# Layer 1 of a graph network, edge sums and linear-attention mixer in one stage: joint square roots, reciprocals per token and head, a later LN2 scaling

## The chip, the core and the metric

One NeuronCore of a Trainium2 chip runs the whole network as one launch. The metric is the device time of one execution in microseconds (us). The kernel before was run three times; the profile is of one further execution of it.

## What is computed

Two layers of graph attention, a mixer and a mixture of experts over 3125 nodes of 256 features with 50000 edges. The change lies in layer 1, where the normed rows `xn` go through a graph attention (`L1_gnn`) and a linear-attention block (`L1_mix`), and both are added to the residual `x`:

```python
# L1_gnn: softmax over the edges of a node, 2 heads of 128
e = leaky_relu(s[src] + t[dst], 0.2)
m = segment_max(e, src); ex = exp(e - m[src])
denom = segment_sum(ex, src)
agg = segment_sum((ex / denom[src])[:, :, None] * Wh[dst], src)

# L1_mix: 8 heads of 32
q_phi = phi(x @ Wq + bq)                       # phi(x) = x + 1 if x > 0 else exp(x)
z = 1 / (einsum(q_phi, k_sum) + 1e-6)          # one value per token and head
out = einsum(q_phi, kv, z) @ Wo + bo
x = layernorm(x + out, ln1_g, ln1_b)
ff = relu(x @ W1 + b1) @ W2 + b2
x = layernorm(x + ff, ln2_g, ln2_b)

x = x + L1_gnn(xn) + L1_mix(xn)
```

## The kernel before

The program is a row of stages with a barrier of all engines between them. Two stages matter here.

**The node stage** is `layer_norm(m, "ln2", Gnn1Nodes(...))`. VectorE (DVE) takes the statistics of the residual `X`, 25 tiles of 125 nodes, and writes the normed tiles to `XN` (L276), five tiles to a turn of a loop. TensorE (PE) transposes `XN` and multiplies it with the edge layer's weights (L242); the results, after a bias (L2401), are stored to DRAM as the table `wh_dram`, 258 words per node. The four PSUM banks of the product are released by DVE (`kept`, L2395) only when all 25 tiles are normed. GpSimd (POOL) has nothing to do in this stage.

**The mixer stage** is `sums_and_mix1`. It does two things side by side, both in 25 tiles.

The *edge sums* go through the edges in sorted order, 25 tiles of 128 lanes x 16 columns. For each tile POOL issues 16 indirect DMAs (`gather`, L2622), which fetch the table row of the far end of every edge into one of four buffers `he_buf`. DVE's `logits` (L2789 to L2805) makes the running maxima, ScalarE's (ACT) `weigh` takes the exponential (L2725) and multiplies 16 columns by their weights (L2730, 32 instructions per tile), DVE's `sums` (L2813 to L2831) adds them up along the columns (15 instructions of L2827) and copies the last column to `he_last` (L2830), from which the next tile starts. SP stores the buffer (L2640), and `gather(t)` waits until the store of tile t - 4 has landed.

The *mixer* takes the nodes in 12 chunks of two tiles and one chunk of one tile (`LAST` = 12). First the keys of all tiles are summed into the tables `kv` and `ks`. Then per chunk c: queries on PE and ACT, `values` on PE (q times `kv`, and q times `ks`, a table that has the sum of a head's keys repeated for all 32 columns of that head, so that the denominators come out in full width), `attention` on DVE (L2857 to L2862: add 1e-6, reciprocal of 500 columns, product), `output` on PE, the statistics and the norm LN1 on DVE and ACT, then the feed-forward part `up`, `hidden`, `down` on PE and ACT, and LN2 with gain and shift on DVE (`after_feed_forward`, L2871 to L2876), which adds the result to `X`.

Each engine has one list of work, written out by hand, in which it goes on in order. DVE's is:

```python
for c in range(LAST):
    t = c * CT
    logits(t)
    if c >= 2:
        after_feed_forward(c - 2)
    attention(c)
    sums(t)
    spread_of(c, 0)
    logits(t + 1)
    after_attention(c)
    sums(t + 1)
    if c:
        spread_of(c - 1, 1)
```

`spread_of(c, i)` makes the variance of norm i, ACT's `root(c, i)` (L2759) its square root, and `after_attention` and `after_feed_forward` begin with a wait for that root. Square root and exponential lie in different tables of ACT, so each change between them is a table load. After the loop come the last chunk, with `logits` and `sums` of tile 24 behind most of it.

Of the kernel before, what the change touches and what calls it, by code (L numbers as in the profile page):

```python
# [20 lines left out]
P = 125  # L21
NT = N // P
D = 256
# [231 lines left out]


def layer_norm(m, tag, product=None):

    nc = m.nc
    with Stage(m):  # L260
# [4 lines left out]
        with nc.Block() as block:  # L265
# [16 lines left out]
            if product is not None:  # L282
                @block.sync
                def _(sp):
                    product.load(sp)
                    product.store(sp)

# [2045 lines left out]
class Gnn1Nodes(NodeProduct):  # L2333
# [5 lines left out]
    def __init__(self, m, s_logits):  # L2339
# [8 lines left out]
        self.row_stored = [m.sem(f"h1_stored{i}") for i in range(4)]  # L2348

    def load(self, sp):  # L2350
        io, F = self.m.io, self.F
        self.loads(sp, self.w[:, :, 0:D], io["L1_gnn_W_w"].rearrange("(k p) d -> p k d", p=128))
        self.loads(sp, self.bias[:, 0:D], io["L1_gnn_W_b"].partition_broadcast(128))
        for i in range(2):
# [4 lines left out]
    def store(self, sp):  # L2359
# [8 lines left out]
        for i in range(4):  # L2368
            sp.wait_ge(self.row_stored[i], 16 * len(range(i, NT, 4)))

# [83 lines left out]
class Mix1:  # L2454
# [5 lines left out]
    def __init__(self, m, hT):  # L2460
# [7 lines left out]
        self.norm2 = m.sb("m1_norm2", [P, 2, D])  # L2468
        self.kv = m.sb("m1_kv", [128, K2, 128])
        self.ks = m.sb("m1_ks", [128, K2, 128])  # L2470
# [21 lines left out]
    def load(self, sp):  # L2492
# [3 lines left out]
        for i, name in enumerate(("ln2_g", "ln2_b")):  # L2496
            self.loads(sp, self.norm2[:, i, :], io["L1_mix_" + name].partition_broadcast(P))
# [49 lines left out]
    def keys_vector(self, dve, between):  # L2547
# [21 lines left out]
        dve.wait_ge(self.mask_ready, 1)  # L2569
        for k in range(K2):  # L2570
            dve.tensor_tensor(self.kv[:, k, :], m.ps[4 + k][:, 0:128], self.bmask[:, :], ALU.mult)
            dve.tensor_scalar(self.ks[:, k, :], self.bmask[:, :], m.ps[4 + k][:, 128:129], None, ALU.mult)
# [5 lines left out]
def sums_and_mix1(m, ed, spread, result, last):  # L2578
# [12 lines left out]
    with Stage(m):  # L2591
# [7 lines left out]
        top = m.sb("he_top", [128, H])  # L2599
# [4 lines left out]
        y1, y2 = (m.sb(f"m1_y{i}", [P, CT, D]) for i in (1, 2))  # L2604
        st, mv, rs = ([m.sb(f"m1_{n}{i}", [P, CT] + d) for i in range(2)] for n, d in (("st", [6]), ("mv", [2]), ("rs", [])))
        rows, stored = ([m.sem(f"he_{k}{i}") for i in range(R)] for k in ("rows", "stored"))
        e_ready, e_exp, weighted, summed = (m.sem("he_" + k) for k in ("e_ready", "e_exp", "weighted", "summed"))
        names = ("q_made", "q_phi", "o_made", "o_ready", "o_made2", "var0", "std0",
                 "y_ready", "y_turned", "y_moved", "up", "acted", "f_made", "f_read", "var1", "std1")
# [4 lines left out]
        with nc.Block() as block:  # L2614
            @block.gpsimd
            def _(pool):
                def gather(t):
                    j = t % R
                    if t >= R:
                        pool.wait_ge(stored[j], 16 * (t // R))  # L2620
                    for c in range(BC):
# [24 lines left out]
            def _(pe):  # L2646
# [74 lines left out]
            def _(act):  # L2721
# [11 lines left out]
                def queries(c):  # L2733
                    w = width(c)
                    act.wait_ge(S["q_made"], c + 1)
# [379 lines left out]
```

## Time and profile before

| | |
|---|---|
| median of three runs | 3669.36 us (3667.32 to 3671.26) |
| the profiled execution, its own time | 3668.52 us |
| its span, first to last instruction | 3666.8 us |
| granted TensorE clock, mean | 0.817 |
| busy over the span: PE / DVE / ACT / POOL | 63% / 52% / 38% / 36% |
| mixer stage | about 2101 to 2738 us |

The busy shares are means over stages with quite different limits: POOL is idle in most of them and issues gathers without a pause in the mixer stage. So the change has to be read from the stage's own rows. An engine's timeline gives, for each instruction or run of like ones, its start, its length, and in brackets how long the engine sat idle before it and what ended that.

### The profile page before, as it was taken

The page shows a single profiled execution, that of the slowest core. Times are in us where ns is not written, and L with a number is a line of the kernel's source. Part 1 is how long each engine was busy: PE and PEld are TensorE (multiplying, and loading weights), DVE is VectorE, ACT ScalarE, POOL GpSimd, SP SyncE. Part 2 cuts the span into 40 slices and gives each one's busy share as a digit, 9 for nine tenths or more (in the row PEclk, how much of TensorE's full clock was granted, in tenths as well). Part 3 has the DMA queues.
Part 4 walks back from the last instruction along what each step waited for, and adds up shares of the span by engine and source line. Part 5 has one row for each costly group of instructions (what it writes and reads, how often), then busy time and mean ns, then how long its engine had stood idle before and what let it go on. Part 6 is the DMA issues. An engine that isn't in the chain of part 4 may idle for free. (4 is left out here: it accounts for less than half of the span.)

```text
span 3666.8 us, 46561 instructions
## 1 busy us (share of the span) xinstructions
PE 2294.2 (63%) x14200; PEld 1691.4 (46%) x14200; DVE 1916.0 (52%) x4517; ACT 1385.1 (38%) x3055; POOL 1328.0 (36%) x1276
## 2 busy tenths in 40 slices
PE   3477646455579995664000386777760368999996
PEld 3352233354446664442000265555550346888874
DVE  5889825477511116896658567777754531111112
ACT  3359724465321112476000126777640112222221
POOL 0000005000077777877051067777706051000033
PEclk9999978676589996898555687888875589999998
DMA  1220021200033222311230236666622124445532
GB/s 57 75 98 0 6 49 33 100 1 0 4 69 76 43 44 57 93 36 7 82 132 3 55 89 221 196 215 201 196 85 72 60 55 162 182 180 186 196 103 75
DMA packets 166244, 329.47 MB, mean 90 GB/s; under 512 B 68141, under 2 KB 126813, under 8 KB 157941
## 3 DMA queue, kind: packets, MB, share of 16 engines
q0 software_dynamic: 66656, 153.23, 14.8%
q1 hardware_dynamic: 98944, 162.06, 13.4%
q10 hardware_dynamic: 520, 12.80, 0.8%
q8 instruction: 45, 0.74, 0.1%
q14 instruction: 79, 0.64, 0.1%
HBM read 220.15 MB, written 107.51 MB: 89 GB/s over the span
## 5 line engine op out<-in xcount | busy, mean ns | idle before, releaser
L1634 POOL DMA_INDIRECT ge_near<-gat_src,s_other x512 | 530.2, 1036 | 162.5 <-issue 162.5
L2622 POOL DMA_INDIRECT he_buf<-wh_dram,s_other x400 | 392.9, 982 | 122.4 <-issue 122.4
L177 PE MATMUL bank<-ident,XN 125*128 125x125 f32 x250 | 53.5, 340 | 441.3 <-DVE XN L276 400.7
L2270 ACT ACTIVATE x_hT<-bank,x_w 128x256 f32<-128x256 f32 x256 | 121.4, 474 | 370.8 <-PE bank L2247 370.8
L177 PEld LDWEIGHTS bank<-ident,XN 125*128 125x128 f32 x250 | 41.0, 190 | 451.0 <-DVE XN L276 402.4
L2730 ACT ACTIVATE he_buf<-he_buf,he_e 128x128 f32<-128x128 f32 x800 | 236.4, 387 | 2.5
L2256 PE MATMUL bank<-x_w,x_hT 128*128 128x256 f32 x1024 | 229.4, 382 | 6.9 <-ACT x_hT L2270 6.7
L2247 PE MATMUL bank<-x_xT,x_w 128*128 128x256 f32 x1024 | 227.9, 381 | 6.9 <-DMA x_w<-in_L_ffn_packed,x_rows 6.9
L1938 DVE TENSOR_TENSOR XN<-bank,arena 125x256 f32 (+1 forms) x100 | 42.5, 425 | 334.6 <-PE bank L1911 334.6
L367 POOL DMA_INDIRECT g_near<-xt_dram,g_idx x25 | 30.4, 1217 | 514.6 <-DMA g_idx<-in_first_src 507.3
L2247 PEld LDWEIGHTS bank<-x_xT,x_w 128*128 128x128 f32 x1024 | 195.6, 191 | 34.2 <-issue 7.3
L2256 PEld LDWEIGHTS bank<-x_w,x_hT 128*128 128x128 f32 x1024 | 191.9, 190 | 39.3 <-issue 13.2
L2827 DVE SCALAR_TENSOR_TENSOR he_buf<-he_buf,he_cont 128x256 f32<-128x256 f32 x375 | 182.8, 488 | 30.4 <-ACT he_buf L2730 0.9
L1911 PE MATMUL bank<-arena 128*125 128x256 f32 x800 | 180.0, 382 | 21.6 <-ACT arena L1924 21.6
L1904 PE MATMUL bank<-XT,arena 128*128 (+1 forms) x448 | 174.9, 543 | 24.0 <-DMA arena<-in_L_ffn_b 24.0
L2209 POOL DMA_INDIRECT x_w<-in_L_ffn_packed,x_rows x32 | 30.1, 939 | 436.2 <-DVEq L2293 424.7
L1924 ACT ACTIVATE arena<-bank,arena 128x500 f32<-128x500 f32 (+1 forms) x112 | 70.9, 633 | 307.9 <-PE bank L1904 306.9
L1911 PEld LDWEIGHTS bank<-arena 128*125 128x125 f32 x800 | 147.8, 187 | 62.6 <-issue 29.6
L1203 ACT ACTIVATE s_far<-row,s_ki 128x512 f16<-128x512 f16 x256 | 157.0, 707 | 10.7 <-DVE s_nsr L1039 6.7
L1169 PE MATMUL bank<-XN 128*128 128x512 f16 (+1 forms) x488 | 118.5, 366 | 51.5 <-DVE XN L1053 51.4
L2282 DVE COPY x_xT<-bank 128x512 f32<-128x512 f32 x32 | 22.1, 691 | 227.5 <-PE bank L2237 227.5
L2291 DVE TENSOR_TENSOR x_ys<-bank,x_w 128x256 f32<-128x256 f32 x64 | 27.2, 425 | 207.7 <-PE bank L2256 207.7
(667 smaller groups left out, 6020.6 us busy)
## 6 DMA issues: line engine op xcount, KB each, us to landing
he_result<-he_buf SPq DMA_DIRECT2D x25, 2080.0 KB, 7.8
XN<-s_a_dram SPq DMA_DIRECT2D x57, 512.0 KB
x_y<-XN SPq DMA_DIRECT2D x24, 500.0 KB
x_x<-zero SPq DMA_DIRECT2D x1, 8192.0 KB, 26.8
ge_near<-gat_src,s_other POOLq DMA_INDIRECT x512
x_xs<-x_x SPq DMA_DIRECT2D x32, 256.0 KB, 8.9
x_y<-x_ys SPq DMA_DIRECT2D x32, 256.0 KB
he_buf<-wh_dram,s_other POOLq DMA_INDIRECT x400, 2.9
```

The lines of the kernel that those rows point to most:

```text
L177: last = pe.transpose(m.ps[j][:, k * P:(k + 1) * P], m.XN[:, bass.ds(t * D + k * 128, 128)], m.ident[:P, :P])
L1169: pe.matmul(near, self.oav[j % 2][:, 8 * h + c, :], self.rv[2 * (j % 2) + h][:, c, :], start=False, stop=False)
L1203: last = act.activation(self.far[:, 4 * h + c, :], self.m.row16[:, 0:self.cols], ACT.Sign, bias=bias[:, bass.ds(u * BC + 8 * h + 4 + c, 1)])
L1634: pool.indirect_dma_start(out=G[:, c, :], out_offset=None, in_=m.gat_src, in_offset=bass.IndirectOffsetOnAxis(ap=ed.other[:, c:c + 1], axis=0)
L1904: last = pe.matmul(m.ps[f % 4][:, 0:nt * P], w.w1[e][:, k, f * 128:(f + 1) * 128], m.XT[:, bass.ds(c * CH + k * N, nt * P)], start=k == 0, ...
L1911: last = pe.matmul(m.ps[4 + j % 2][:P, 0:D], self.hT[:, f, j * P:(j + 1) * P], w.w2[e][:, f, :], start=f == 0, stop=f == FC - 1)
L2247: last = pe.matmul(m.ps[f % 4][:, 0:TS], w1[j][:, k, f * 128:(f + 1) * 128], xT[j][:, k, :], start=k == 0, stop=k == K2 - 1)
L2256: last = pe.matmul(m.ps[4 + s][:, 0:D], hT[j][:, f, s * 128:(s + 1) * 128], w2[j][:, f, :], start=f == 0, stop=f == FC - 1)
L2270: act.activation(hT[j][:, f, :], m.ps[f % 4][:, 0:TS], ACT.Gelu, bias=w[j][:, OB1 + f:OB1 + f + 1]).then_inc(acted, 1)
L2622: pool.indirect_dma_start(out=buf[j][:, c, 0:HF + H], out_offset=None, in_=m.wh_dram, in_offset=bass.IndirectOffsetOnAxis(ap=ed.other[:, t ...
L2730: done = act.activation(f, f, ACT.Copy, scale=e[j][:, c, h:h + 1])
L2827: dve.scalar_tensor_tensor(v[:, c, 0:HF], v[:, c - 1, 0:HF], spread.cont[:, lo + c:lo + c + 1], v[:, c, 0:HF], ALU.mult, ALU.add)
```

## The change

- `root(c, 0)` and `root(c - 2, 1)` stand next to each other in ACT's list, behind both `weigh` of the chunk; DVE norms a chunk (`first_norm`) behind `sums(t + 1)`. DVE's two `logits` of a chunk come ahead of its two `sums`.
- `ks` has 4 columns, one per head of its half. PE makes one denominator per token and head (16 per token in two halves of 4 heads for two tiles), DVE adds 1e-6, takes the reciprocal of these and copies each over 32 columns (`reciprocals`), and PE turns the copies into the layout of the values (`z_ready`, four products with the identity). ACT copies the values from PSUM (`keep_values`), and `attention` is one product.
- LN2: `second_variance(c - 1)` writes (f - mean) * gain to one of two buffers and frees the PSUM bank; `second_norm(c - 2)` multiplies with 1/std and adds to `X`, one chunk later. The shift of LN2 is added to `X` ahead of all this, in the node stage, by POOL: five additions of 125x1280.
- `sums` takes the running sums from the last column of the buffer before, without the copy to `he_last`. In return `gather(t)` waits, beside the store of tile t - 4, for `sums(t - 3)`.
- At the end, `logits` and `sums` of tile 24 stand inside the loop's pattern, ahead of LN1 of the last chunk.

The diff, cut:

```diff
+    def beside(self, pool, normed):
+        pool.wait_ge(self.shift_loads.sem, self.shift_loads.all)
+        for t in range(0, NT, 5):
+            pool.wait_ge(normed, t + 5)
+            x = self.m.X[:, t * D:(t + 5) * D].rearrange("p (t d) -> p t d", d=D)
+            pool.tensor_tensor(x, x, self.shift[:, :].unsqueeze(1).broadcast_to((P, 5, D)), ALU.add)
...
                     if t >= R:
                         pool.wait_ge(stored[j], 16 * (t // R))
+                        pool.wait_ge(summed, t - R + 2)
...
-                    for bank, table in ((m.ps[2], x.kv), (m.ps[1], x.ks)):
+                    for j in range(tiles_of(c)):
                         for o in range(K2):
-                            pe.matmul(two(bank, w)[:, o, :], table[:, o, :], qr[:, o, 0:w], start=True, stop=False)
-                            done = pe.matmul(two(bank, w)[:, o, :], table[:, o, :], ql[:, o, 0:w], start=False, stop=True)
+                            out = m.ps[1][:P, (j * K2 + o) * 4:(j * K2 + o) * 4 + 4]
+                            pe.matmul(out, qr[:, o, j * P:(j + 1) * P], x.ks[:, o, :], start=True, stop=False)
+                            done = pe.matmul(out, ql[:, o, j * P:(j + 1) * P], x.ks[:, o, :], start=False, stop=True)
+                    done.then_inc(S["z_made"], 1)
...
+                    pe.wait_ge(S["z_ready"], c + 1)
+                    for j in range(tiles_of(c)):
+                        for o in range(K2):
+                            done = pe.matmul(two(m.ps[1], w)[:, o, j * P:(j + 1) * P],
+                                             x.per_head[:, j, o * 128:(o + 1) * 128], m.ident[:P, :P],
+                                             start=True, stop=True)
...
-                    if c >= 2:
-                        root(c - 2, 1)
+                    if c:
+                        move(c - 1)
+                    keep_values(c)
                     weigh(t)
                     if c:
                         hidden(c - 1)
-                    root(c, 0)
-                    weigh(t + 1)
-                    queries(c + 1)
+                    if c < LAST:
+                        weigh(t + 1)
+                    root(c, 0, rs[2])
+                    if c >= 2:
+                        root(c - 2, 1, rs[c % 2])
+                    if c < LAST:
+                        queries(c + 1)
...
-                for c in range(LAST):
+                for c in range(LAST + 1):
                     t = c * CT
+                    reciprocals(c)
                     logits(t)
-                    if c >= 2:
-                        after_feed_forward(c - 2)
                     attention(c)
+                    if c < LAST:
+                        logits(t + 1)
                     sums(t)
-                    spread_of(c, 0)
-                    logits(t + 1)
-                    after_attention(c)
-                    sums(t + 1)
+                    first_variance(c)
+                    if c < LAST:
+                        sums(t + 1)
+                    first_norm(c)
                     if c:
-                        spread_of(c - 1, 1)
+                        second_variance(c - 1)
+                    if c >= 2:
+                        second_norm(c - 2)
+                second_norm(LAST - 1)
+                second_variance(LAST)
+                second_norm(LAST)
```

**DVE, from the norm of a chunk to the next chunk's edge sums.** Before (`m_y` is a normed chunk, `m_room` the attention's arrays, `he_e` the edge weights):

```order
L2847 RECIPROCAL m_rs<-m_rs 125x2
L2850 TENSOR_SCALAR m_y<-bank,m_mv,m_rs 125x256 x2
L2871 TENSOR_TENSOR m_y<-m_y,m_norm 125x512
L2873 TENSOR_TENSOR m_y<-m_y,m_norm 125x512
L2876 TENSOR_TENSOR X<-m_y,X 125x512
L2857 TENSOR_SCALAR m_room<-bank 128x500
L2859 RECIPROCAL m_room<-m_room 128x500
L2861 TENSOR_TENSOR m_room<-bank,m_room 128x500
L2813 TENSOR_SCALAR he_e<-he_e,he_cont 128x2
```

and with the change (`m_recip` holds 16 reciprocals per token pair, `m_gain` the gain of LN2):

```order
L2928 SCALAR_TENSOR_TENSOR m_y<-bank,m_mv,m_gain 125x256 x2
L2935 RECIPROCAL m_rs<-m_rs 125x2
L2939 SCALAR_TENSOR_TENSOR X<-m_y,m_rs,X 125x256 x2
L2893 TENSOR_SCALAR m_recip<-bank 125x16
L2896 RECIPROCAL m_recip<-m_recip 125x16
L2899 COPY m_per_head<-m_recip 125x256 x2
L2837 TENSOR_TENSOR he_e<-he_buf,he_ke 128x32
```

The reciprocal of 500 columns is one of 16, and three passes of 512 columns over a chunk are two of 256 per tile.

**ACT, the end of the stage.** Before, from the weights of tile 23 on:

```order
L2730 ACTIVATE he_buf<-he_buf,he_e 128x128 x32
L2737 ACTIVATE m_room<-bank,m_nbq 128x125 x2
L2739 ACTIVATE m_room<-bank,m_bq 128x125 x2
L2741 ACTIVATE m_room<-m_room 128x2x125
L2759 ACT_TABLE_LOAD
L2759 ACTIVATE m_rs<-m_rs 125x2
L2747 ACTIVATE XT<-bank,m_s,m_g 128x250 x2
L2753 ACTIVATE m_room<-bank,m_b 128x250 x8
L2759 ACTIVATE m_rs<-m_rs 125x1
```

and with the change, from the queries of the last chunk on:

```order
L2777 ACTIVATE m_room<-m_room 128x2x125
L2790 ACTIVATE XT<-bank,m_s,m_g 128x250 x2
L2783 COPY m_room<-bank 128x125 x2
L2759 ACTIVATE he_e<-he_e 128x34
L2764 ACTIVATE he_buf<-he_buf,he_e 128x128 x32
L2799 ACTIVATE m_room<-bank,m_b 128x250 x8
L2805 ACT_TABLE_LOAD
L2805 ACTIVATE m_rs<-m_rs 125x1
L2805 ACTIVATE m_rs<-m_rs 125x2 x2
```

The weights of tile 24 (the 32 instructions) stand ahead of the hidden layer of chunk 11 (the 8); before they stood behind the hidden layer of chunk 12.

## Rows read from the trace of the kernel before

**Rows 1.** The waits of POOL in the mixer stage: for what, total us, times, longest.
```profile
POOL he_buf L2622 <- issue: 117.0, 384, 0.3
```

**Rows 2.** Timeline of POOL: last gather of tile 23 and of tile 24.
```profile
2646.30 0.95 POOL L2622 DMA_INDIRECT he_buf<-wh_dram,s_other  x1 [0.30 <-issue]
...
2666.94 0.94 POOL L2622 DMA_INDIRECT he_buf<-wh_dram,s_other  x1 [0.30 <-issue]
```

**Rows 3.** Line L2622, all 400 gathers.
```profile
DMA to landing us min/median/max: 2.7/2.9/8.0
```

**Rows 4.** Timeline of DVE over one chunk.
```profile
2397.23 0.23 DVE L2813 TENSOR_SCALAR he_e<-he_e,he_cont 128x2 f32<-128x2 f32 x1
...
2407.63 0.76 DVE L2837 BATCH_NORM_STATS2 m_st<-bank 125x6 f32<-125x256 f32 x2
...
2415.10 0.17 DVE L2847 RECIPROCAL m_rs<-m_rs 125x2 f32<-125x2 f32 x1 [4.06 <-ACT m_rs L2759]
...
2427.36 0.76 DVE L2837 BATCH_NORM_STATS2 m_st<-bank 125x6 f32<-125x256 f32 x2
...
2428.59 0.18 DVE L2789 TENSOR_TENSOR he_e<-he_buf,he_ke 128x32 f32<-128x32 f32 x1
...
2430.72 0.17 DVE L2847 RECIPROCAL m_rs<-m_rs 125x2 f32<-125x2 f32 x1
...
2432.07 0.69 DVE L2871 TENSOR_TENSOR m_y<-m_y,m_norm 125x512 f32<-125x512 f32 x1
...
2434.37 0.68 DVE L2857 TENSOR_SCALAR m_room<-bank 128x500 f32<-128x500 f32 x1
2435.12 3.28 DVE L2859 RECIPROCAL m_room<-m_room 128x500 f32<-128x500 f32 x1
...
2439.28 0.23 DVE L2813 TENSOR_SCALAR he_e<-he_e,he_cont 128x2 f32<-128x2 f32 x1
```

**Rows 5.** Timeline of DVE at the end: after the last sums, and the next stage's first instruction.
```profile
2730.87 0.43 DVE L2837 BATCH_NORM_STATS2 m_st<-bank 125x6 f32<-125x256 f32 x1
...
2738.29 0.29 DVE L1373 TENSOR_SCALAR hc_dg<-ident,s_key 128x128 f32<-128x128 f32 x1 [3.66 <-PEq L73]
```

**Rows 6.** Line L2830, copy of the last column: ns min/median/max.
```profile
L2830 DVE COPY he_last<-he_buf x25: 294/297/535, 2200.8 to 2730.5; 128x258 f32<-128x258 f32 x25
```

**Rows 7.** Line L2943: 100 small products of another stage, start of first and last.
```profile
L2943 PE MATMUL bank<-r_wr,XT x100: 355/357/377, 2906.1 to 2926.9; 128*125 128x8 f32 x100
```

**Rows 8.** Timeline of ACT at the end: hidden layer of chunk 11, weights of tile 24.
```profile
2694.84 0.83 ACT L2753 ACTIVATE m_room<-bank,m_b 128x250 f32<-128x250 f32 x2 [11.61 <-PE bank L2687]
...
2720.41 9.46 ACT L2730 ACTIVATE he_buf<-he_buf,he_e 128x128 f32<-128x128 f32 x32
```

**Rows 9.** Timeline of PE at the end: down(11), turn(12), up(12), down(12).
```profile
2700.78 0.69 PE L2697 MATMUL bank<-m_rows,ones 1*125 1x256 f32 x2 [0.92 <-ACT m_room L2753]
...
2710.11 0.38 PE L2677 MATMUL bank<-ident,m_y 125*128 125x125 f32 x2
2712.64 5.46 PE L2687 MATMUL bank<-XT,m_w 128*128 128x125 f32 x32 [2.16 <-ACTq L2749]
2718.82 0.69 PE L2697 MATMUL bank<-m_rows,ones 1*125 1x256 f32 x2 [0.71 <-ACT m_room L2753]
```

**Rows 10.** DMA issues of the page: store of a tile, KB each, us to landing.
```profile
he_result<-he_buf SPq DMA_DIRECT2D x25, 2080.0 KB, 7.8
```

**Rows 11.** Timeline of POOL: a gather that lies beside the LN2 passes of DVE.
```profile
2433.88 1.23 POOL L2622 DMA_INDIRECT he_buf<-wh_dram,s_other  x1 [0.30 <-issue]
```

**Rows 12.** Timeline of DVE and PE in the node stage: the normed tiles, the first product.
```profile
2046.69 7.03 DVE L276 TENSOR_SCALAR XN<-X,ln_mean,ln_rstd  x20 [0.29 <-issue]
...
2053.47 0.77 PE L242 MATMUL bank<-h_w,XT 128*125 128x260 f32 x1 [6.48 <-DVEq L2395]
```

**Rows 13.** Groups of POOL by line: busy us, mean ns of one.
```profile
L1280 POOL MEMSET he_ke<- 128x800 f32 x1 | 0.8, 764 | 135.5 <-POOLq L73 135.5
...
L2504 POOL MEMSET m_room<- 128x128 f32 x1 | 0.2, 205 | 0.0
```

More of the change, by code:

```diff
@@ L286, in _ @@
                     product.store(sp)
+                @block.gpsimd
+                def _(pool):
+                    product.beside(pool, normed)
             def root(act):
@@ L2741, in queries, with keep_values, move @@
                     act.activation(ql[:, :, 0:w], ql[:, :, 0:w], ACT.Exp, scale=-1.0).then_inc(S["q_phi"], 1)
-                def hidden(c):
+                def keep_values(c):
+                    w = width(c)
+                    act.wait_ge(S["v_made"], c + 1)
+                    for o in range(K2):
+                        done = act.copy(oT[:, o, 0:w], two(m.ps[2], w)[:, o, :])
+                    done.then_inc(S["v_kept"], 1)
+                def move(c):
                     w = width(c)
@@ L2749, in hidden @@
                     act.drain().then_inc(S["y_moved"], 1)
+                def hidden(c):
+                    w = width(c)
                     for f in range(FC):
@@ L2811, in sums @@
                     lo, hi = t * BC, (t + 1) * BC
+                    old = buf[(t - 1) % R][:, BC - 1, :] if t else last
                     dve.wait_ge(e_exp, t + 1)
@@ L2814, in sums @@
                     dve.drain()
-                    dve.tensor_tensor(last[:, HF:HF + H], last[:, HF:HF + H], first, ALU.mult)
+                    dve.tensor_tensor(den[:, :], old[:, HF:HF + H], first, ALU.mult)
                     dve.drain()
@@ L2822, in sums @@
                         f = slice(h * F, (h + 1) * F)
[L2823 removed]
+                        dve.scalar_tensor_tensor(v[:, 0, f], old[:, f], e[j][:, BC, h:h + 1], v[:, 0, f], ALU.mult, ALU.add)
                     for c in range(1, BC):
@@ new lines, in attention, with first_variance, first_norm @@
+                    dve.tensor_tensor(oT[:, :, 0:w], two(m.ps[1], w), oT[:, :, 0:w], ALU.mult)
+                    dve.drain().then_inc(S["o_ready"], 1)
+                def first_variance(c):
+                    dve.wait_ge(S["o_made2"], c + 1)
+                    variance(c, m.ps[6], rs[2]).then_inc(S["var0"], 1)
+                def first_norm(c):
+                    nt, r = tiles_of(c), rs[2]
+                    dve.wait_ge(S["std0"], c + 1)
+                    dve.reciprocal(r[:, 0:nt], r[:, 0:nt])
+                    dve.drain()
+                    for j in range(nt):
+                        dve.tensor_scalar(y1[:, j, :], out_of(m.ps[6], j), mv[:, j, 0:1], r[:, j:j + 1],
+                                          ALU.subtract, ALU.mult)
+                    dve.drain().then_inc(S["y_ready"], 1)
@@ new lines, in second_variance, with second_norm @@
+                def second_variance(c):
+                    dve.wait_ge(S["f_made"], c + 1)
+                    variance(c, m.ps[7], rs[c % 2]).then_inc(S["var1"], 1)
+                    for j in range(tiles_of(c)):
+                        dve.scalar_tensor_tensor(y2[c % 2][:, j, :], out_of(m.ps[7], j), mv[:, j, 0:1], x.gain2[:, :],
+                                                 ALU.subtract, ALU.mult)
+                    dve.drain().then_inc(S["f_read"], 1)
+                def second_norm(c):
+                    nt, r = tiles_of(c), rs[c % 2]
+                    dve.wait_ge(S["std1"], c + 1)
+                    dve.reciprocal(r[:, 0:nt], r[:, 0:nt])
+                    dve.drain()
+                    for j in range(nt):
+                        xx = m.X[:, (c * CT + j) * D:(c * CT + j + 1) * D]
+                        dve.scalar_tensor_tensor(xx, y2[c % 2][:, j, :], r[:, j:j + 1], xx, ALU.mult, ALU.add)
```

119 lines of the change are left out of this document (53 added, 66 removed).

## The prediction

> **What bounds the kernel now.** The page's slices show the stage of the change, 2101 to 2738 us, with DVE and ACT busy for about 0.7 and POOL for 0.7, so busy shares don't tell which of them sets the pace. The waits do. POOL's row in the table of waits [rows 1] has one releaser only: 384 gathers, each issued 0.3 us after the one before. No wait for a free buffer is among them, so POOL issues without a pause from the second tile to the last. From the last gather of tile 23 to that of tile 24 are 2666.94 - 2646.30 = 20.64 us [rows 2], 41.3 for the two tiles of a chunk; a gather lands 2.9 us after its issue [rows 3].
>
> DVE's timeline of one chunk runs from 2397.23 to the same instruction at 2439.28, 42.05 us [rows 4]. So DVE needs 0.8 us more per chunk than POOL: both run at nearly the same pace and DVE falls slowly behind. In its 42.05 us lies one real wait, 4.06 us at L2847 for a square root of ACT. At the end the last gather has landed by 2666.94 + 0.94 + 2.9 = 2670.8, and the next stage starts at 2738.29 [rows 2, 3, 5]. In these 67 us DVE, ACT and PE work off what is left.
>
> The reading: what DVE saves inside the chunks can't be had, since POOL's gathers go on at 41.3 us per chunk; only what comes **behind the last gathers** can get shorter.
>
> **The change, part by part.** Inside a chunk, on DVE [rows 4]:
> - `sums` takes 2407.63 - 2397.23 = 10.40 us, the copy in it 0.30 and a gap of 0.1 [rows 6]. Without it, 10.0.
> - `logits` 2.13 (2428.59 to 2430.72), variance 1.23 (2427.36 to 2428.59) and the norm 1.35 (2430.72 to 2432.07) stay.
> - `attention` took 2434.37 to 2439.28, 4.91, of which 3.28 is the reciprocal. One product of 500 columns is left, 0.8. `reciprocals` is new: two instructions of 16 columns (0.17 each, like L2847) and two copies of 256 (0.3 each), with gaps 1.3; 0.9 for the single tile of the last chunk.
> - LN2 took 3.65 (2430.72 to 2434.37). `second_variance` gets two instructions of 256 columns more, 1.0, so 2.2; `second_norm` is a small reciprocal and two of 256, 1.35.
>
> New chunk: 2 x 2.13 + 2 x 10.0 + 1.23 + 1.35 + 0.8 + 1.3 + 2.2 + 1.35 = 32.5 us, without the 4.06 of waiting, since the root is now asked for ten microseconds before it is used. Against POOL's 41.3 that leaves DVE waiting some 9 us per chunk for rows. The saving of 9.5 x 12 = 114 us is therefore hidden by the gathers.
>
> ACT loses two table loads per chunk and gets a copy of the values; PE trades four wide products of `ks` for 16 small ones (at (2926.9 - 2906.1)/99 = 0.21 each [rows 7], 3.4 us) and four products with the identity. All this has the cover of the same 9 us. If the cover were gone, PE's 3.4 us would come on DVE's path at `reciprocals`.
>
> **The end of the stage** is the term that counts. Rows of tile 23 land at 2646.30 + 0.95 + 2.9 = 2650.1 [rows 2, 3]. From there, by the new order: logits(23) 2652.3, sums(22) 2662.3, variance 2663.5, sums(23) 2673.5, norm 2674.9, second_variance(10) 2677.1, second_norm(9) 2678.4, reciprocals(12) 2679.3, logits(24) 2681.4. Now ACT weighs tile 24, exponential and 9.46 us [rows 8], to 2691.2; only then comes the hidden layer of chunk 11, which took 2694.84 to 2700.78 until `down` could start [rows 8, 9]: 2697.1. down(11) 9.3 (2700.78 to 2710.11): 2706.4. Variance, root and the move of chunk 12, 2.5 (to 2712.64): 2708.9. up(12) 6.2 (to 2718.82): 2715.1; down(12), one tile, half of 9.3: 2719.8; second_variance, second_norm and the last copies 2.7: 2722.5. The store of tile 24 leaves at 2692 and has long landed. Before, the end was such a store: the sums were done at 2730.8, and 7.8 us for it [rows 5, 10] reach 2738.6 against 2738.29 measured. A change of stage with nothing in flight I put at 1.2. New start of the next stage: 2723.7, **14.6 us earlier**.
>
> POOL's own stream gets a little shorter. A gather beside the LN2 passes took 1.23 us against 0.95 for most [rows 11, 2]; these passes over two SBUF arrays become fewer. One such gather per chunk is 12 x 0.28 = 3.4; I take 2. Bounds for the stage's end: 12 to 20 us gained.
>
> **The additions on POOL.** They lie in the node stage, where DVE norms 25 tiles; the last 20 take 7.03 us, and PE's first product starts at 2053.47, released by DVE's L2395 after the last of them [rows 12]. What delays these tiles delays the whole stage. POOL adds 5 tiles as soon as 5 are normed, so four of its five additions fall among the tiles 6 to 25.
>
> That DVE and POOL get into each other's way is in the rows: the copy of 258 columns takes 294 to 297 ns and up to 535 while gathers run [rows 6], and the gather above 0.28 more [rows 11]. No row shows a POOL addition. The nearest are fills: 764 ns for 800 columns, 205 for 128 [rows 13], so 0.83 ns per column and 0.1 us. An addition of 1280 columns has two inputs and an output: 1.2 us if the three streams run side by side, 3.4 if one after the other. I take two in a row, 2.2 us, and that DVE stands still for each: 4 x 2.2 = 8.8. The ends are 0 (DVE is not held) and 4 x 3.4 = 13.6. A gain is excluded, as DVE does in this stage what it did before.
>
> The Trainium skill, "SBUF — State Buffer", section "Who interferes with whom", speaks against this part: VectorE in a two-port mode and GpSimd hold their shared port pair exclusively, and the other fully blocks. By "GPSIMD Engine Reference", section "Performance versus the Vector engine", an addition of 2048 fp32 columns takes 4497 ns, an estimate of 2.9 us for 1280. By both, the term would be 11.5 and the total about 3664.
>
> **Sum:** 3668.5 - 14.6 - 2 + 8.8 = 3660.7 against the profiled execution. The median of the runs, 3669.36, stands 0.84 above that execution, so the forecast is **3661.5 us**, 0.21% faster. No change here means within 0.2%, 7.3 us, about what a measurement of this kernel can tell.
>
> **Rivals.**
> 1. *DVE is not held in the node stage.* For it: the held copies above are few. Then 3669.4 - 16.6 = 3652.8. Chance 0.10.
> 2. *DVE is held for the whole of each addition at the slow price*, 13.6: 3666.4, no measurable change. For it: the 535 ns copy shows that DVE does wait. The rule above gives the same case with 3664. Chance 0.25.
> 3. *Slower: the gathers stall.* `gather(t + 3)` now waits for `sums(t)`. With rows t + 1 landing at L, sums(t) ends at L + 2.1 + 10.0 = L + 12.1, and the gather is due at L - 2.9 + 20.6 = L + 17.7. The margin is 5.6 us. Each us beyond it stops POOL once per chunk. It decides from 7.0 us of delay on: 1.4 us x 11 chunks = 15 eat the gain and 0.2% more, 3677. The place is the new round PE - DVE - PE for `z`; for it speaks that PE runs the small products at 0.21 us, against it that DVE has 9 us to spare. Chance 0.06.
> 4. *The new end is no shorter*: weights of tile 24 ahead of chunk 11's hidden layer, and PE slow after its waits, take back 7 to 16 us: 3669 to 3678. Chance 0.07.
> 5. *The gathers don't bound*, the rows only look so, and 114 us come in: 3556. The 384 pauses of 0.3 us stand against it. Chance 0.02.
>
> That the edit doesn't do what it says (roots still apart, copies left) would change nothing above, as these parts are hidden.
>
> **How the numbers follow.** The forecast has 0.50, the rivals 0.50. Inside the forecast the additions cost 5 to 11 us, which straddles the 0.2%: two thirds of it, 0.33, is faster, the rest no change. With rival 1 (0.10), rival 5 (0.02) and the upper end of the gain in rival 2 (0.04): faster 0.49. Slower: rival 3 and half of rival 4, 0.09. No change: 0.42. The ends of the bounds are -20 + 0 and -12 + 13.6; with a fifth left out, the range is 3651 to 3670.
>
> **What would show it.** Right: POOL's waits still 0.3 us each; DVE waits about 9 us per chunk at `logits` of the odd tile for DMA; no DVE wait for a root except at the end; the node stage 5 to 11 us longer, with a DVE idle beside four POOL additions of about 2.2 us; the stage from its first gather to the next stage's start 15 to 17 us shorter. Wrong: POOL waiting for DVE's sums, or the node stage unchanged, or the last chunk's `down` ending later than 2724 on the old scale.

## The result and the profile after

The changed kernel takes 3659.04 us (median of 18 runs, 3643.71 to 3664.13), the kernel before 3671.07 us beside it (18 runs, 3663.51 to 3678.86). The ratio is 0.9963, with a 95% interval of [0.9954, 0.9973]: faster by 10 to 17 us. Forecast were 3661.5 us and a gain of 7.8 us. The profiled execution took 3650.15 us (span 3648.4, granted clock 0.814); 11.9 us of its distance of 18.4 us to the one before lie in stages ahead of the node stage, which the change does not touch and whose length scatters by as much (the node stage starts at 2032.71 us here, and at 2045.63 and 2051.34 in e7 and e8 below, which are the same up to there). So what follows compares spans of stages, measured from marks inside one trace.

The marks: a) VectorE's (DVE) first normed tile in the node stage, b) the first fill of the mixer stage on GpSimd (POOL), c) the end of the last gather, d) the first DVE instruction of the next stage. The timelines of the kernel before, DVE and POOL, for a) and b); c) and d) are in [rows 2, 5]:

```profile
2044.59 1.81 DVE L276 TENSOR_SCALAR XN<-X,ln_mean,ln_rstd  x5 [0.39 <-issue]
...
2100.93 0.76 POOL L1280 MEMSET he_ke<- 128x800 f32 x1 [135.50 <-POOLq L73]
```

The same four marks in the timelines of the changed kernel:

```profile
2032.71 1.81 DVE L279 TENSOR_SCALAR XN<-X,ln_mean,ln_rstd  x5 [0.39 <-issue]
...
2097.17 0.76 POOL L1287 MEMSET he_ke<- 128x800 f32 x1 [42.65 <-POOLq L73]
...
2661.15 1.19 POOL L2644 DMA_INDIRECT he_buf<-wh_dram,s_other  x1 [0.30 <-issue]
...
2716.62 0.29 DVE L1380 TENSOR_SCALAR hc_dg<-ident,s_key 128x128 f32<-128x128 f32 x1 [1.05 <-PEq L73]
```

From these, and from the same marks of each experiment (us; "gathers" is b to c, "behind" is c to d):

| kernel | node stage (a to b) | mixer stage (b to d) | gathers | behind them |
|---|---|---|---|---|
| before | 56.34 | 637.36 | 566.95 | 70.41 |
| changed | 64.46 | 619.45 | 565.17 | 54.28 |
| e1_norm_late | 56.86 | 627.52 | 565.16 | 62.36 |
| e2_shift_dve | 56.81 | 619.88 | 567.39 | 52.49 |
| e3_before_half | 55.68 | 637.84 | 534.61 | 103.23 |
| e4_after_half | 64.47 | 585.79 | 508.28 | 77.51 |
| e5_adds_late | 61.07 | 616.45 | 563.70 | 52.75 |
| e6_tail_early | 56.75 | 621.14 | 566.97 | 54.17 |
| e7_more_dve | 64.42 | 618.32 | 565.83 | 52.49 |
| e8_wide | 64.40 | 621.29 | 564.17 | 57.12 |
| e9_more_dve3 | 64.51 | 663.87 | 600.99 | 62.88 |
| e10_tail_order | 56.48 | 615.92 | 566.86 | 49.06 |

In the pair, the stretch behind the gathers gives 16.1 us, the gathers 1.8, and the node stage takes 8.1 back: 9.8 us net. The interval of the runs begins at 10. The changed kernel and e5_adds_late have the same code in the mixer stage and differ by 3.0 us in it, so a smaller difference between two rows of that column is no finding.

**The waits inside the stage.** The waits of POOL and of DVE in the changed kernel's mixer stage (total us, times, longest):

```profile
POOL he_buf L2644 <- issue: 116.4, 382, 0.3
...
POOL he_buf L2644 <- DVEq L2878: 0.6, 2, 0.3
```
```profile
DVE he_e L2837 <- DMA he_buf<-wh_dram,s_other: 71.6, 12, 7.2
DVE m_room L2907 <- PE bank L2692: 19.9, 12, 2.0
DVE m_recip L2893 <- PE bank L2683: 18.6, 12, 4.4
DVE m_st L2883 <- PE bank L2736: 16.0, 2, 8.8
DVE m_rs L2917 <- ACT m_rs L2805: 4.7, 1, 4.7
```

POOL still pauses for its 0.3 us only [rows 1]; the new wait for DVE's sums shows twice, 0.3 us each. DVE now waits once per chunk for gathered rows, 71.6 / 12 = 6.0 us, and twice for the new round through PE, (19.9 + 18.6) / 12 = 3.2 us. The wait of [rows 4] for a square root is gone from the chunks; one is left, 4.7 us in the last chunk.

**The node stage.** The timelines of POOL, DVE and PE there:

```profile
2034.68 2.88 POOL L2386 TENSOR_TENSOR X<-X,h_shift 125x1280 f32<-125x1280 f32 x1 [81.12 <-DVE XN L279]
...
2047.44 3.00 POOL L2386 TENSOR_TENSOR X<-X,h_shift 125x1280 f32<-125x1280 f32 x1 [1.20 <-DVE XN L279]
2051.64 2.88 POOL L2386 TENSOR_TENSOR X<-X,h_shift 125x1280 f32<-125x1280 f32 x1 [1.20 <-DVE XN L279]
```
```profile
2034.81 2.90 DVE L279 TENSOR_SCALAR XN<-X,ln_mean,ln_rstd  x1 [0.29 <-issue]
...
2034.81 16.75 DVE L279 TENSOR_SCALAR XN<-X,ln_mean,ln_rstd  x20 [0.29 <-issue]
...
2051.98 2.56 DVE L2420 COPY s_logits<-h_row 125x2 f32<-125x2 f32 x1
2054.66 0.43 DVE L2418 TENSOR_TENSOR h_row<-bank,h_bias 125x260 f32<-125x260 f32 x1
2055.16 0.17 DVE L2420 COPY s_logits<-h_row 125x2 f32<-125x2 f32 x1
```
```profile
2042.93 2.07 PE L242 MATMUL bank<-h_w,XT 128*125 128x260 f32 x4 [7.82 <-DVEq L2412]
```

An addition takes 2.88 to 3.00 us. (The two DVE lines at 2034.81 are the same start in a short and in a longer stretch of the timeline: the first tile alone, and all 20.) The normed tile that starts beside the first addition ends at 2037.71, just behind the addition's end at 2037.56. The 20 tiles took 7.03 us before [rows 12] and take 16.75 now: 9.7 more, 2.4 for each of the four additions that fall among them. The fifth holds a copy of two columns, 0.17 us elsewhere, for 2.56.

**The end.** The timelines of POOL, DVE, ACT and PE from the last gather of tile 23 on:

```profile
2640.68 0.95 POOL L2644 DMA_INDIRECT he_buf<-wh_dram,s_other  x1 [0.30 <-issue]
...
2643.53 0.19 DVE L2837 TENSOR_TENSOR he_e<-he_buf,he_ke 128x32 f32<-128x32 f32 x1 [7.24 <-DMA he_buf<-wh_dram,s_other]
...
2675.03 0.23 ACT L2759 ACTIVATE he_e<-he_e 128x34 f32<-128x34 f32 x1 [1.51 <-DVEq L2854]
2675.36 9.46 ACT L2764 ACTIVATE he_buf<-he_buf,he_e 128x128 f32<-128x128 f32 x32
2684.72 1.50 ACT L2799 ACTIVATE m_room<-bank,m_b 128x250 f32<-128x250 f32 x4
...
2690.14 0.69 PE L2731 MATMUL bank<-m_rows,ones 1*125 1x256 f32 x2 [0.92 <-ACT m_room L2799]
...
2699.45 0.38 PE L2711 MATMUL bank<-ident,m_y 125*128 125x125 f32 x2
2701.99 5.46 PE L2721 MATMUL bank<-XT,m_w 128*128 128x125 f32 x32 [2.15 <-ACTq L2792]
2708.16 0.69 PE L2731 MATMUL bank<-m_rows,ones 1*125 1x256 f32 x2 [0.71 <-ACT m_room L2799]
```

Forecast and trace, with the trace shifted by 6.57 us so that the rows of tile 23 land at the forecast's 2650.1:

| step | forecast | trace, shifted |
|---|---|---|
| exponential of tile 24 | 2681.4 | 2681.6 |
| down(11) begins | 2697.1 | 2696.7 |
| down(11) ends, turn(12) | 2706.4 | 2706.0 |
| up(12) | 2708.9 | 2708.6 |
| down(12) | 2715.1 | 2714.7 |
| next stage | 2723.7 | 2723.2 |

### The profile page after: what moved, and what is told of

It is laid out like the page before. It is cut to its first block and busy times, and to the rows that moved or that the text cites. A ratio compares the mean times of both kernels' runs of the same rounds, so it can differ in the third digit from the quotient of the medians.

```text
span 3648.4 us, 46958 instructions
## 1 busy us (share of the span) xinstructions
PE 2306.2 (63%) x14396; PEld 1721.7 (47%) x14396; DVE 1866.3 (51%) x4504; ACT 1360.1 (37%) x3059; POOL 1331.2 (36%) x1281
## 5 line engine op out<-in xcount | busy, mean ns | idle before, releaser
L1641 POOL DMA_INDIRECT ge_near<-gat_src,s_other x512 | 522.5, 1020 | 162.6 <-issue 162.6
L2644 POOL DMA_INDIRECT he_buf<-wh_dram,s_other x400 | 389.8, 974 | 122.4 <-issue 121.8
```

The costliest lines, as they stand in the source:

```text
L1641: pool.indirect_dma_start(out=G[:, c, :], out_offset=None, in_=m.gat_src, in_offset=bass.IndirectOffsetOnAxis(ap=ed.other[:, c:c + 1], axis=0)
L2644: pool.indirect_dma_start(out=buf[j][:, c, 0:HF + H], out_offset=None, in_=m.wh_dram, in_offset=bass.IndirectOffsetOnAxis(ap=ed.other[:, t ...
```

## Experiments: where the gain comes from

**e1_norm_late.** The kernel before, with the first root and the first norm of a chunk moved behind the odd tile's weights and sums:

```diff
                     hidden(c - 1)
-                    root(c, 0)
                     weigh(t + 1)
+                    root(c, 0)
...
-                    after_attention(c)
                     sums(t + 1)
+                    after_attention(c)
```

> The kernel before with one thing changed: DVE norms a chunk (LN1) behind sums(t + 1) and ACT takes its root behind weigh(t + 1). Wide reciprocals, copies of the last column, LN2 in one piece and the order at the end stay as before; no additions on POOL. Theory A (the gathers set the pace, and the only thing that made DVE slower than they are is its wait of 4 us per chunk for the root): DVE needs 42.05 - 4.06 = 38.0 us per chunk, less than the 41.3 of the gathers, so it no longer lags at the end; attention(12) comes about 17 us earlier and the mixer stage, 637.4 us before, takes 620 to 624; the node stage stays at 56.3; total 13 to 17 us less than before, so as fast as the changed kernel or a few us faster. Theory B (reciprocals, LN2 and copies are what shortens the stage): 4 us per chunk are not enough, the stage stays at 630 or more, total at most 7 us less than before.

Measured: 3657.47 us (12 runs) against 3667.12 (23 runs), ratio 0.9972 [0.9954, 0.9990]. The mixer stage is 627.5 us, between the two theories: 9.8 of the 17.9 us. Behind the gathers lie 62.4 us instead of 70.4. The prediction had read that DVE needs 0.8 us more per chunk than POOL [rows 2, 4]: over 12 chunks some 9 us of backlog. The reciprocal of the last chunk starts 18.6 us behind the last gather before, and 10.4 us in e1: 8.2 us of backlog are gone, and 8.0 us of the end with them. That is less than the 4 us per chunk of theory A, and DVE's waits in e1 show where the rest went:

```profile
DVE he_e L2813 <- ACTq L2726: 28.5, 13, 2.8
DVE m_rs L2847 <- ACT m_rs L2759: 21.1, 26, 7.2
```

Before, they were 6.4 and 54.2 us. Of the 33 us that the waits for roots give back, 22 go into waits for ACT's exponentials. What the other half of the gain is was open, so the next run adds one thing.

**e6_tail_early.** e1, and tile 24 taken ahead of the hidden layer of chunk 11:

```diff
+                logits(LAST * CT)
                 after_feed_forward(LAST - 2)
                 attention(LAST)
+                sums(LAST * CT)
                 spread_of(LAST, 0)
                 after_attention(LAST)
                 spread_of(LAST - 1, 1)
                 after_feed_forward(LAST - 1)
-                logits(LAST * CT)
-                sums(LAST * CT)
                 spread_of(LAST, 1)
...
                     act.drain().then_inc(S["y_moved"], 1)
+                    if c == LAST - 1:
+                        weigh(LAST * CT)
                     for f in range(FC):
...
                 hidden(LAST)
-                weigh(LAST * CT)
                 root(LAST, 1)
```

> The kernel before, with the first norm behind the odd tile's sums (as in e1_norm_late), and with the last tile's logits, weights and sums taken ahead of the hidden layer of chunk 11. Nothing else of the change: wide reciprocals, LN2 as it was, row copies, four table loads per chunk. Theory A (all that the change gains is order: its gain of 17.9 us in the mixer stage is the two moves): mixer 619 to 622 us against 637.4 before. Theory B (the smaller DVE work of the change is needed for the other half): mixer 625 or more.

Measured: 3646.87 us (10 runs) against 3667.27 (19 runs), ratio 0.9951 [0.9933, 0.9968]. Mixer 621.1 us, behind the gathers 54.2, as in the changed kernel (54.3). This is theory A. Its waits, POOL and DVE:

```profile
POOL he_buf L2622 <- issue: 117.0, 384, 0.3
```
```profile
DVE he_e L2814 <- ACTq L2726: 27.6, 12, 3.6
DVE m_st L2838 <- PE bank L2702: 15.4, 2, 8.1
DVE m_rs L2848 <- ACT m_rs L2761: 14.1, 24, 2.2
```

There is no wait for rows here: DVE still does all of its old work and just keeps up. So **two moves in the order of the work are enough for the gain of the mixer stage**, 16.2 of its 17.9 us; behind the gathers 8.0 us come by the first and 8.2 by the second (62.36 - 54.17). The narrow reciprocals, the later LN2, the saved copies and the saved table loads are not needed for it; no run has them with the old order, so what they would give there is not shown. This kernel has no additions on POOL either, and its ratio is below the changed kernel's, though the two intervals overlap.

**e8_wide.** The other way round: the changed kernel with the wide denominators back.

```diff
-            dve.tensor_scalar(self.ks[:, k, :], heads, m.ps[4 + k][:, 128:129], None, ALU.mult)
+            dve.tensor_scalar(self.ks[:, k, :], self.bmask[:, :], m.ps[4 + k][:, 128:129], None, ALU.mult)
...
+                    for bank, table in ((m.ps[2], x.kv), (m.ps[1], x.ks)):
+                        for o in range(K2):
+                            pe.matmul(two(bank, w)[:, o, :], table[:, o, :], qr[:, o, 0:w], start=True, stop=False)
+                            done = pe.matmul(two(bank, w)[:, o, :], table[:, o, :], ql[:, o, 0:w], start=False, stop=True)
...
-                    keep_values(c)
...
-                    reciprocals(c)
...
-                    dve.wait_ge(S["v_kept"], c + 1)
-                    dve.tensor_tensor(oT[:, :, 0:w], two(m.ps[1], w), oT[:, :, 0:w], ALU.mult)
+                    dve.tensor_scalar(ql[:, :, 0:w], two(m.ps[1], w), 1e-6, None, ALU.add)
+                    dve.drain()
+                    dve.reciprocal(ql[:, :, 0:w], ql[:, :, 0:w])
+                    dve.drain()
+                    dve.tensor_tensor(oT[:, :, 0:w], two(m.ps[2], w), ql[:, :, 0:w], ALU.mult)
```

> The changed kernel with one part undone: denominators for all 128 columns by wide products and the reciprocal of 500 columns, no per-head reciprocals, no products with the identity to spread them, no copy of the values on ScalarE. Theory A (that part is hidden behind the gathers): mixer 618 to 624 us against 619.5, as VectorE gets 2.8 us more per chunk and had 6 us of waiting for rows. Theory B (the chunk's chain through PE and VectorE is as long as the gathers and has no room): 12 x 2.8 = 34 us more, 650 or over.

Measured: 3659.38 us (10 runs) against 3667.27, ratio 0.9982 [0.9966, 0.9998]; mixer 621.3 us, 1.8 over the changed kernel's and so within the scatter, the node stage as there. This is theory A: the cover was there, and DVE's wait for rows falls from 71.6 us to 33.4.

```profile
DVE he_e L2824 <- DMA he_buf<-wh_dram,s_other: 33.4, 11, 4.6
DVE m_room L2893 <- PE bank L2682: 28.5, 11, 4.5
```

## Experiments: how long the cover is

**e3_before_half and e4_after_half.** In the kernel before and in the changed one, from the fifth tile on only 8 of a tile's 16 columns of rows are fetched (the other half of the rows is left out; the rest of the work runs on what the buffer holds).

```diff
-                    for c in range(BC):
+                    for c in range(BC if t < R else BC // 2):
                         pool.indirect_dma_start(
...
-                    dve.wait_ge(rows[j], 16 * BC * (t // R + 1))
+                    dve.wait_ge(rows[j], 16 * (BC + BC // 2 * (t // R)))
```

> The kernel before, but from the fifth tile on only 8 of the 16 columns of a tile are gathered; the other columns keep what the buffer held, so the output is not the reference's. POOL's load is halved, and half of the gathered bytes with it. Theory A (DVE's chain of 42 us per chunk runs just behind the gathers and is not set by them): the mixer stage, 637.4 us, gets at most 3 to 10 us shorter, and DVE still waits about 4 us per chunk for the root. Theory B (gathers alone set the pace before the change): some 100 us shorter.

> The changed kernel with the same half of the gathers left out, output not the reference's. Theory A (the change makes DVE's chunk some 9 us shorter, and the gathers hide it): mixer stage 45 to 75 us shorter than the 619.5 of the changed kernel, the waits of DVE for rows all but gone, and POOL now waiting for DVE's sums. Theory B (the new round of PE and DVE for the reciprocals, or ACT, holds the chunk at 41 us anyway): less than 15 us shorter.

Measured: 3663.29 and 3616.2 us (one run each); mixer 637.8 us, no shorter than before, and 585.8, 33.7 shorter than the changed kernel's. In e3 POOL waits 188.4 us for the stores of its buffers, and DVE still 55.9 us for roots. So before the change DVE's chain, with its waits for ACT in it, set the pace; the gathers were nearly as long, and halving them gave nothing. In the changed kernel the gathers do set the pace. But 33.7 us is neither theory's number. The waits of e4 show what comes next:

```profile
POOL he_buf L2644 <- DVEq L2878: 162.6, 20, 16.2
```
```profile
DVE m_recip L2893 <- PE bank L2683: 25.6, 12, 4.4
...
DVE he_e L2837 <- DMA he_buf<-wh_dram,s_other: 17.0, 2, 10.2
DVE m_room L2907 <- PE bank L2692: 16.8, 12, 2.0
...
DVE m_rs L2917 <- ACT m_rs L2805: 15.6, 11, 6.4
```

With rows late in two chunks only, DVE waits for PE (25.6 + 16.8) and for ACT (15.6), 58 us in all or 4.8 per chunk, and POOL waits for DVE. From one attention product to the next are 37.3 us, as a mean of seven chunks in a row without a wait for rows, against 41.0 for the same chunks of the changed kernel. The prediction had put DVE's chunk at 32.5; the 4.8 us between are as long as these waits. Much of DVE's saving ends in the round through PE that the change itself puts in.

**e7_more_dve and e9_more_dve3.** The changed kernel with one and with three reciprocals of 500 columns on scratch per chunk, where DVE waits for rows:

```diff
                     attention(c)
                     if c < LAST:
+                        for _ in range(3):
+                            dve.reciprocal(extra[:, :], extra[:, :])
+                            dve.drain()
                         logits(t + 1)
```

> The changed kernel, with one reciprocal of 500 columns (3.3 us) on scratch added on VectorE in each of 12 chunks, ahead of the odd tile's logits, where VectorE waits 7.2 us for gathered rows. Theory A (gathers set the pace, the time is there to spare): mixer 618 to 622 us against 619.5, the wait for rows 3.3 us shorter each. Theory B (VectorE's chain sets it): 12 x 3.3 = 40 us more, 659.

> As e7_more_dve, with three reciprocals of 500 columns (9.8 us) in place of one in each of the 12 chunks, ahead of the odd tile's logits. It asks how long the cover is, and what happens when it is used up. Theory A (only the 6.0 us per chunk in which VectorE waits for rows are free; its 3.2 us of waits for PE stay): 12 x (9.8 - 6.0) = 46 us more, mixer 660 to 668 us, and POOL's gathers begin to wait for VectorE's sums. Theory B (all 9.2 us of waiting are free, as the prediction counted them): 12 x 0.6 = 7 us more, mixer 622 to 630.

Measured: 3659.02 us and 3706.61 us (one run each); mixer 618.3 (no change) and 663.9 (44.4 more). This is theory A in both: 12 x (9.8 - 6.0) = 46 were expected of the second. Its waits, POOL and DVE:

```profile
POOL he_buf L2645 <- issue: 116.5, 374, 1.5
POOL he_buf L2645 <- DVEq L2879: 39.5, 10, 4.8
```
```profile
DVE m_room L2908 <- PE bank L2693: 16.1, 12, 2.0
DVE m_st L2884 <- PE bank L2737: 16.0, 2, 8.8
DVE m_recip L2894 <- PE bank L2684: 15.6, 12, 4.4
```

The wait for rows is used up; the waits for PE, 2.6 us per chunk, are still there, so they were never free time. And now POOL waits 4 us at a time for the sums.

## Experiments: the additions and the end

**e2_shift_dve.** The changed kernel without the additions on POOL; DVE adds the shift of LN2 per chunk, ahead of the odd tile's logits.

```diff
+                def shift(c):
+                    nt = tiles_of(c)
+                    xx = m.X[:, c * CT * D:(c * CT + nt) * D].rearrange("p (j d) -> p j d", d=D)
+                    dve.tensor_tensor(xx, xx, x.shift2[:, :].unsqueeze(1).broadcast_to((P, nt, D)), ALU.add)
...
                     if c < LAST:
+                        shift(c)
+                        if c == 0:
+                            shift(LAST)
                         logits(t + 1)
```

> The changed kernel without the five additions on POOL in the node stage; DVE adds the shift of LN2 to a chunk of the residual inside the mixer stage, just ahead of the logits of the odd tile, where the trace of the changed kernel shows it waiting up to 7 us for rows. Theory A (the additions hold DVE in the node stage, and DVE has time to spare in the mixer): node stage back from 64.5 to 56.3 us, mixer stage within 2 us of the 619.5 of the changed kernel; total 16 to 19 us less than before, 7 to 9 less than the changed kernel. Theory B (DVE's time in the mixer counts): 13 additions of about 0.75 us make the mixer stage 8 to 10 us longer, and nothing is gained against the changed kernel.

Measured: 3650.52 us (12 runs) against 3667.12, ratio 0.9960 [0.9943, 0.9976]. Node stage 56.8 us, 7.7 less than with the additions; mixer 619.9, no longer than with them. This is theory A.

**e5_adds_late.** The changed kernel, with all additions behind the last normed tile:

```diff
         for t in range(0, NT, 5):
-            pool.wait_ge(normed, t + 5)
+            pool.wait_ge(normed, NT)
```

> The changed kernel, but all five POOL additions of the shift wait for the last of the 25 normed tiles, so that they run one after the other (5 x 2.95 = 14.7 us) beside VectorE's row loop and no longer beside the norms. Measured before this run: node stage 56.3 us without the additions, 64.5 with them; the 20 norms 7.03 and 16.75. Theory A (any VectorE instruction on SBUF is held while a POOL addition runs, small ones too): the norms take 7.0 again, single instructions of the row loop, copies of two columns among them, take 2 to 3 us, and the node stage is 60 to 71 us. Theory B (only the large passes over SBUF arrays are held; the 2.56 us copy was a chance): node stage 56 to 58.

Measured: 3651.72 us (one run); node stage 61.1 us. The timelines of POOL and DVE:

```profile
2052.92 14.29 POOL L2386 TENSOR_TENSOR X<-X,h_shift 125x1280 f32<-125x1280 f32 x5 [88.47 <-DVE XN L279]
```
```profile
2045.73 7.04 DVE L279 TENSOR_SCALAR XN<-X,ln_mean,ln_rstd  x20 [0.28 <-issue]
...
2058.83 0.43 DVE L2418 TENSOR_TENSOR h_row<-bank,h_bias 125x260 f32<-125x260 f32 x1
2059.33 2.21 DVE L2420 COPY s_logits<-h_row 125x2 f32<-125x2 f32 x1
2061.66 0.43 DVE L2418 TENSOR_TENSOR h_row<-bank,h_bias 125x260 f32<-125x260 f32 x1
2062.16 2.23 DVE L2420 COPY s_logits<-h_row 125x2 f32<-125x2 f32 x1
```

The norms are back at 7.0 us. The copies of two columns are held, those at L2420 up to 2.23 us, while the additions of 260 columns at L2418, one operand of which is in PSUM, run at their usual 0.43 beside the same POOL instruction. So theory A is right about the length and the small copies, and wrong about "any VectorE instruction on SBUF".

**e10_tail_order.** e2, with another order behind the last gathers:

```diff
                     values(c)
+                    if c == LAST:
+                        up(c - 1)
                     output(c)
                     if c:
-                        up(c - 1)
+                        if c < LAST:
+                            up(c - 1)
                         down(c - 1)
...
                     keep_values(c)
+                    if c == LAST:
+                        hidden(c - 1)
                     weigh(t)
-                    if c:
+                    if 0 < c < LAST:
                         hidden(c - 1)
...
-                root(LAST - 1, 1, rs[(LAST - 1) % 2])
                 move(LAST)
+                root(LAST - 1, 1, rs[(LAST - 1) % 2])
```

> The kernel of e2_shift_dve with another order behind the last gathers: PE takes the up product of chunk 11 ahead of chunk 12's output product, ScalarE the hidden layer of chunk 11 ahead of weighing tile 24, and the move of chunk 12 ahead of chunk 11's second root. Theory A (the stage's end is the chain that the prediction wrote down: weigh 24, hidden 11, down 11, up 12, down 12): down 11 starts some 5 us earlier, up 12 about 4.5, the mixer stage is 614 to 617 us against 619.9. Theory B (another wait ends last there, as tile 24's sums, which come 6 us later): mixer 619 or more.

Measured: 3639.39 us (6 runs) against 3664.72 (11 runs), ratio 0.9928 [0.9905, 0.9951]: the shortest of all kernels here that leave no work out. Mixer 615.9 us, 4.0 less than in e2, behind the gathers 49.1. This is theory A. The up product of chunk 12 in PE's timeline, and two stretches by windows (length, busy time of PE, its weight loads, DVE, ACT and POOL, granted clock, DMA share, GB/s), of e10:

```profile
2690.65 6.74 PE L2712 MATMUL bank<-XT,m_w 128*128 128x125 f32 x32 [0.92 <-ACTq L2786]
...
2669.00:2690.00 21.00, 19.03 (x87) 14.78 (x85) 11.85 (x35) 14.70 (x45) 0.00 (x0) 0.99 0.12 51
2690.00:2698.00 8.00, 6.74 (x32) 6.55 (x32) 3.38 (x12) 3.21 (x11) 0.00 (x0) 0.58 0.32 135
```

and the same product, and the window around it, of e2:

```profile
2698.31 3.92 PE L2712 MATMUL bank<-XT,m_w 128*128 128x125 f32 x32 [2.16 <-ACTq L2783]
...
2698.00:2703.00 5.00, 3.98 (x33) 3.78 (x33) 2.17 (x7) 2.72 (x9) 0.00 (x0) 1.00 0.00 0
```

It begins 33.2 us behind the end of the last gather (2657.49), in e2 39.4 (2658.90): 6.2 us earlier, more than the 4.5 expected. But it takes 6.74 us in place of 3.92, at a granted clock of 0.58, near the lower of the two levels (1.2 of 2.4 GHz), although PE had been busy for 19 of the 21 us ahead of it; in e2 the clock is 1.00. So 2.8 of the 6.2 us are given back.

## Why the prediction came out as it did, point by point

- **The place of the gain** was named rightly: behind the last gathers, 16.1 us measured for 14.6 forecast, within the bounds of 12 to 20, and each step of the chain in the table above is within half a microsecond. e6 shows that order alone gives as much. The table sets the landing of tile 23's rows equal, and so leaves out an error of the sum: it counts the 2.9 us of a gather from the end of its issue. In the trace they count from its start, as the gather starts at 2640.68 and DVE goes on at 2643.53. That is 0.95 of the 1.5 us that were missing. The 1.2 us for the change of stage came from no row; DVE is idle for 1.05 there.
- **"What DVE saves inside the chunks can't be had"** holds for this kernel: e8 gives 2.8 us per chunk back to DVE at a price of 1.8 us in all, and e7 3.3 us at none. The backlog is the exception: e1 takes only waiting out of DVE's chunks, and 8.0 us of the end go with it.
- **"DVE waiting some 9 us per chunk for rows"** failed. It is 6.0 for rows and 3.2 for PE, at `reciprocals` and at `attention`. The prediction counted the round through PE as covered by the same 9 us; e9 shows that its waits are a part of the chain, as they stay when the rest is used up. This changed no term of the sum, but the cover is a third shorter than said, and rival 5's 114 us were never behind the gathers: with half of them gone, e4 finds 33.7.
- **"The gathers bound the chunks"** did not hold for the kernel before. e3 halves the gathers there and gains nothing; DVE's 42.05 us [rows 4], the longer of the two, was the bound. It holds for the changed kernel, for which the terms of the end were worked out.
- **The stream, 2 us**: measured 1.8, but not shown to be what the prediction said. For it: the 400 gathers themselves take 389.8 us in place of 392.9, and about 3 us of this come from gathers beside LN2's passes over SBUF (13 of over 1.05 us before, 3 after). Against it: e1 keeps the LN2 passes and its gathers take 389.9 us too. e2 has 392.1, but adds a pass over two SBUF arrays of its own. Most long gathers, 47 of 60 before, stand beside other work, above all the running sums, which the change keeps. So the size of the term is open.
- **The additions, 8.8 us**: the node stage is 8.1 longer, and e2 gets 7.7 back. Two errors cancel. One addition takes 2.95 us and not 2.2, and the fifth, which was not counted, holds a copy: DVE's norms and this copy are 9.7 + 2.4 = 12.1 us longer. Against that, PE's first product starts at 2042.93, ahead of the last normed tile's end at 2051.56, so that DVE finds the first four products ready, for which it waited 4.6 us before; of the 12.1 us, 4 come back. That 8.1 lies near 8.8 is luck. Rival 2's price of 3.4 each was too high (4 x 2.95 = 11.8, not 13.6), and the early start of PE keeps the stage below both.
- Rules weighed there: the Trainium skill, "GPSIMD Engine Reference", section "Performance versus the Vector engine", gave an estimate of 2.9 us (2.8 by columns alone); the trace agrees with 2.88 to 3.00. By the Trainium skill, "SBUF — State Buffer", section "Who interferes with whom", copies and `tensor_scalar` can take the port pair that GpSimd shares, while an instruction with at most one SBUF input outside the two-port modes does not contend. The traces agree on both halves: 2.2 us for the held copies, 0.43 for the additions from PSUM.
- **Rival 3** put the margin of the new wait at 5.6 us. No run measures it. In e7 the sums come no later: the 3.3 us are taken out of the wait for rows, which falls from 71.6 us to 35.5. In e9 the added work is longer than that wait. From one attention product to the next are 44.8 us, 3.8 more than in the changed kernel, and POOL waits once per chunk for about as much, nine times 3.7 to 4.8 us with its usual 0.3 in them. That is by how much DVE's chain is longer, whatever the margin.
- **The size in all**: forecast -7.8, by the stages of the profiled pair -9.8, by the runs -10 to -17. The forecast's 0.21% lies below the whole interval, 0.27 to 0.46%. Of the missing part, 2 us are the terms above. The rest is not placed by any trace here and stays open; it may be scatter, as the same mixer stage took 3.0 us less in e5.

## What to carry to other kernels

When two engines run at the same pace, ask first for the backlog that the slower one carries to the end, and for the order of the work behind the last transfer: here two moves gave nearly all that a rewrite of five parts gave. Before work is moved to an idle GpSimd, look at what VectorE runs beside it: here its copies and scaling passes over SBUF stood still beside each GpSimd addition, so the idle engine was not free. And test a cover by filling it: added work of known length tells waiting time that is free from waiting time that is a part of the chain.

## What the runs showed of the hardware that was not expected

- A DVE copy of two columns is held like a large pass: it takes 2.56 us in the changed kernel and up to 2.23 in e5, 0.17 otherwise, beside a POOL addition of 1280 columns. An addition of 260 columns with an operand in PSUM is not held at all.
- The release that DVE's queue gives behind the norms (L2412) does not wait for the norms to end, though the description of the kernel before and the prediction say that it does. With DVE undisturbed it came 0.25 us before the end of the last one ([rows 12]: 2053.47 against 2053.72); with DVE held by POOL it came 8.6 us before it. What it releases, the PSUM banks, was free all along, so nothing is read too early, and the kernel gets a part of the loss back.
- The last up product of the stage, 32 instructions, takes 3.92 us in e2, 5.46 in the changed kernel and 6.74 in e10, with a granted clock of 1.00 and 0.58 in the first and the last. The forecast had taken its 6.2 us from [rows 9], so its size came out right for the changed kernel, but not for its neighbours.
